# Residual additions and statistics moved off VectorE, the second expert mixture's first blocks set between the attention's last products, and dummy products ahead of three stretches

### What does this kernel compute?

```python
def _L0_attn_ref(x, ...):                     # 8 heads of 16, sparse attention
    scores = einsum('bhqd,bhkd->bhqk', Q, K) * scale
    thr = top_k(scores, k)[0][..., k - 1:k]   # k = 25 of 256
    probs = softmax(where(scores >= thr, scores, -inf))
    attn = einsum('bhqk,bhkd->bhqd', probs, V)
    ...
    return mixed @ Wo.T + bo

def _L0_ffn_ref(x, ...):                      # 8 experts, 2 of them per row
    weights, sel = top_k(x @ gate_w, k=2)
    h = swiglu(x @ dense_1_w.T + dense_1_b)   # then dense_2_w, weighted sum
    ...
x = x + 0.5 * _L0_ffn_ref(_layernorm(x), ...)
x = x + _L0_attn_ref(_layernorm(x), ...)
x = x + 0.5 * _L0_ffn_ref(_layernorm(x), ...)
...
```

### What does the change do?

Three things are done. In the attention, each sequence but the last has x added in PSUM by a product with the identity, and ScalarE instead of VectorE writes the sum to x; the statistics of two of the second mixture's three parts are summed on ScalarE (a copy and a square with accumulation), with the variance on GpSimd. At the border to S1, the third part's norm, routing and scatters are placed one step earlier, its scatters all inside the attention's steps; the first three blocks' transposes and two blocks' first products stand between the last PT and PV products, ahead of the last sequence's output products. TensorE also runs products of ones (128 x 128, bf16) whose result is not used: 28 and 40 ahead of the first mixture, 24 ahead of the last attention step. Sizes and waits of the rest stay.

```diff
+        def pe_busy(e, n, to):
+            for _ in range(n):
+                e.matmul(to[:, 0:P], ones16[:, :], ones16[:, :], start=True, stop=True)
...
                 e.matmul(ebank(b)[:, t * P:t * P + P], aT[:, t * P:t * P + P], wo1, start=False, stop=False)
+                if b < B - 1:
+                    e.matmul(ebank(b)[:, t * P:t * P + P], cst("ident"), x[:, b * S + t * P:b * S + t * P + P],
+                             start=False, stop=False)
...
-        RANK_A0 = {32: 0, 48: 1, 58: 2}
+        RANK_A0 = {32: 0, 48: 1, 57: 2}
...
-        SCATTER_A0 |= {59: (16, 18), 60: (18, 19), 61: (19, 21), 62: (21, 22)}
-        SCATTERED_A0 = 22
+        SCATTER_A0 |= {58 + n: (16 + 2 * n, 18 + 2 * n) for n in range(4)}
...
+                if a == 8 * B - 2:
+                    e.wait_ge(A["c"], scores(8 * B))
+                    pe_busy(e, 24, bank[5])
+            e.wait_ge(A["x"], B - 1)
+            e.wait_ge(M["off"], S1.off_done())
+            pe_block_T(e, S1, 0)
+            pe_a0_PT(e, 8 * B - 1)
             pe_a0_PV(e, 8 * B - 2)
-            pe_a0_PT(e, 8 * B - 1)
+            pe_block_T(e, S1, 1)
             pe_a0_PV(e, 8 * B - 1)
+            e.wait_ge(A["c"], scores(8 * B))
+            pe_block_first(e, S1, 0)
+            pe_block_T(e, S1, 2)
+            e.wait_ge(A["pT"], 8 * B)
+            pe_block_first(e, S1, 1)
...
         def tensor_program(e):
+            e.wait_ge(s_mhalf, 1)
+            pe_busy(e, 28, bank[7])
             e.wait_ge(s_ld[0], 16)
             e.wait_ge(s_set, 5)
             e.matmul(bank[0][:, 0:1], jrow[:, :], cst("ident", 0, 1), start=True, stop=True).then_inc(s_row, 1)
+            pe_busy(e, 40, bank[7])
             e.wait_ge(s_setup, 2)
...
-            e.wait_ge(M["off"], S1.off_done())
+            e.wait_ge(A["nrm"], 2 * B)
             pe_a0_aT(e, B - 1)
...
-            pe_blocks(e, S1, pe_beside_s1)
+            pe_blocks(e, S1, pe_beside_s1, 0)
...
+        def act_a0_x(e, b):
+            e.wait_ge(A["o"], b + 1)
+            e.activation(x[:, b * S:b * S + S], ebank(b)[:, 0:S], ACT.Copy).then_inc(A["x"], 1)
+        def act_sums(e, m):
...
+            for t in range(CT):
+                i = e.activation(xnS[:, m.tile(t)], x[:, m.tile(t)], ACT.Copy, scale=-1.0 / D,
+                                 accum_out=mvM[m.q % 4][:, 2 * t:2 * t + 1])
+        def act_squares(e, m):
...
-            if 2 <= b <= 6 and r == 0:
-                dve_a0_x(e, b - 2)
-                yield
-            elif b >= 6 and r == 7:
-                dve_a0_x(e, b - 1)
-                yield
-            if a in NORM_A0:
+            if a in NORM_A0 and NORM_A0[a] == 2:
                 yield from stats_steps(e, S1.parts[NORM_A0[a]])
                 yield
...
+        def pool_var(e, m):
+            e.wait_ge(R["stats"], 2 * m.q + 2)
+            e.tensor_scalar(rstdM[m.q % 4][:, CT:], statsM[m.q % 4][:, 0:CT], 1.0 / D, LN_EPS, ALU.mult,
+                            ALU.add).then_inc(R["mv"], 1)
...
-            pool_scatter(e, S1, SCATTERED_A0)
```

More of the change, by code:

```diff
@@ L264, in hid @@
             def hid(self, b, s, a):
-                m = 4 + 2 * (b % 2) + s if self.glu else 4 + b % 2
+                m = 4 + 2 * ((b - self.first) % 2) + s if self.glu else 4 + b % 2
                 return bank[m][:, a * BS:a * BS + BS]
@@ L279, in hid @@
             def hid(self, j, s):
-                return bank[4 + 2 * (j % 2) + s if self.glu else 4 + (j + 2) % 4]
+                return bank[4 + 2 * ((j + self.i) % 2) + s if self.glu else 4 + (j + 2) % 4]
         D0 = Dense(0, Part(0, 0, 0, 3, 0), 0)
@@ L607, in pe_beside_s0 @@
                 pe_a0_S(e, LEAD)
[L611 to L615, removed]
-        RANK_A0 = {32: 0, 48: 1, 58: 2}
+        NORM_A0 = {24: 0, 40: 1, 54: 2}
+        T_A0 = {25: 0, 41: 1, 55: 2}
+        LOGITS_A0 = {26: 0, 42: 1, 56: 2}
+        TOP_A0 = {27: 0, 43: 1, 56: 2}
+        CHOICE_A0 = {28: 0, 44: 1, 56: 2}
+        RANK_A0 = {32: 0, 48: 1, 57: 2}
+        SUMS_A0 = {}
         SCATTER_A0 = {33 + n: (n, n + 1) for n in range(8)}
         SCATTER_A0 |= {49 + n: (8 + n, 9 + n) for n in range(8)}
-        SCATTER_A0 |= {59: (16, 18), 60: (18, 19), 61: (19, 21), 62: (21, 22)}
-        SCATTERED_A0 = 22
+        SCATTER_A0 |= {58 + n: (16 + 2 * n, 18 + 2 * n) for n in range(4)}
         def pe_a0(e):
@@ L1058, in act_block_store, with act_blocks @@
                         ysb[b % YSLOTS][:, :]).then_inc(s_ys[b % YSLOTS], 16)
-        def act_blocks(e, g, beside):
-            for n in range(-AHEAD_T, NBLK + 1):
+        def act_blocks(e, g, beside, start=-AHEAD_T):
+            for n in range(start, NBLK + 1):
                 if n + AHEAD_T < NBLK:
@@ L1170, in act_a0_pT, with act_a0_sums, act_a0_squares @@
             e.activation(pT[:, a % 2 * 2 * S:(a % 2 + 1) * 2 * S], bank[6 + a % 2][:, :], ACT.Copy).then_inc(A["pT"], 1)
+        def act_a0_x(e, b):
+            e.wait_ge(A["o"], b + 1)
+            e.activation(x[:, b * S:b * S + S], ebank(b)[:, 0:S], ACT.Copy).then_inc(A["x"], 1)
+        def act_a0_sums(e, b):
+            e.wait_ge(M["x"], 2 * (b - 1))
+            after(e, A["nmr"], 2 * b)
+            for t in range(2):
+                i = e.activation(xn[:, (2 + t) * P:(3 + t) * P], x[:, b * S + t * P:b * S + t * P + P], ACT.Copy, scale=-1.0 / D,
+                                 accum_out=mv[:, t:t + 1])
+            i.then_inc(A["stats"], 1)
+        def act_a0_squares(e, b):
+            e.wait_ge(A["stats"], 2 * b - 2)
+            for t in range(2):
+                i = e.activation(xn[:, (2 + t) * P:(3 + t) * P], x[:, b * S + t * P:b * S + t * P + P], ACT.Square, bias=mv[:, t:t + 1],
+                                 accum_out=mv[:, 2 + t:3 + t])
+            i.then_inc(A["stats"], 1)
+        def act_sums(e, m):
+            e.wait_ge(A["x"], 2 * (m.c + 1))
+            after(e, R["xn"], m.q - 3)
+            after(e, s_sc, 16 * 2 * GT * m.scattered)
+            for t in range(CT):
+                i = e.activation(xnS[:, m.tile(t)], x[:, m.tile(t)], ACT.Copy, scale=-1.0 / D,
+                                 accum_out=mvM[m.q % 4][:, 2 * t:2 * t + 1])
+            i.then_inc(R["stats"], 1)
+        def act_squares(e, m):
+            e.wait_ge(R["stats"], 2 * m.q + 1)
+            for t in range(CT):
+                i = e.activation(xnS[:, m.tile(t)], x[:, m.tile(t)], ACT.Square, bias=mvM[m.q % 4][:, 2 * t:2 * t + 1],
+                                 accum_out=statsM[m.q % 4][:, t:t + 1])
+            i.then_inc(R["stats"], 1)
         def act_a0_aT(e, b):
@@ L1206, in act_a0 @@
                 b, r = a // 8, a % 8
+                if a == 8 * B - 1:
+                    act_a0_pT(e, a - 1)
                 if a >= 2:
@@ L1210, in act_a0 @@
                     act_a0_c(e, a + 3)
-                if a >= 1:
+                if 1 <= a < 8 * B - 1:
                     act_a0_pT(e, a - 1)
@@ L1229, in act_a0 @@
                         act_a0_gate(e, b + 1)
+                if b > 0 and r == 5:
+                    act_a0_x(e, b - 1)
+                if a + 2 in SUMS_A0:
+                    act_a0_sums(e, SUMS_A0[a + 2])
+                elif a + 1 in SUMS_A0:
+                    act_a0_squares(e, SUMS_A0[a + 1])
+                if a + 2 in NORM_A0 and NORM_A0[a + 2] < 2:
+                    act_sums(e, S1.parts[NORM_A0[a + 2]])
+                elif a + 1 in NORM_A0 and NORM_A0[a + 1] < 2:
+                    act_squares(e, S1.parts[NORM_A0[a + 1]])
                 if r == 7:
@@ L1241, in act_a0 @@
                     act_th(e, S1.parts[TOP_A0[a]])
+            e.preload_act_table_set("silu_and_others")
+            act_block_T(e, S1, 0)
             act_a0_pT(e, 8 * B - 1)
+            act_block_T(e, S1, 1)
+            act_block_first(e, S1, 0)
+            act_block_T(e, S1, 2)
+            act_block_first(e, S1, 1)
         def act_a1_xT(e, c):
@@ L1399, in scalar_program @@
             act_a0(e)
-            e.preload_act_table_set("silu_and_others")
             act_a0_aT(e, B - 1)
-            act_blocks(e, S1, act_beside_s1)
+            act_blocks(e, S1, act_beside_s1, 0)
             act_dense(e, D1, act_beside_d1, 1)
@@ L1719, in dve_setup @@
         def dve_setup(e):
+            e.memset(ones16[:, :], 1.0)
             e.memset(mhalf[:, :], -0.5).then_inc(s_mhalf, 1)
-            e.memset(ones16[:, :], 1.0)
             e.wait_ge(s_ld[0], 16)
@@ L2212, in pool_gather @@
                 e.indirect_dma_start(yg[:, y:y + D], None, ys[:, :], at(posg[g.p], g.order[t], k)).then_inc(s_g[t % GY], 16)
+        def pool_var(e, m):
+            e.wait_ge(R["stats"], 2 * m.q + 2)
+            e.tensor_scalar(rstdM[m.q % 4][:, CT:], statsM[m.q % 4][:, 0:CT], 1.0 / D, LN_EPS, ALU.mult,
+                            ALU.add).then_inc(R["mv"], 1)
         def pool_a0_rstd(e, b):
+            if b in SUMS_A0.values():
+                e.wait_ge(A["stats"], 2 * b - 1)
```

(8 more changed lines are left out.)

### What does the profiler show before the change?

How to read it: one execution, slowest core, us unless ns; L and a number is a source line. 1 busy time by engine, 2 the same in 40 slices (tenths; PEclk the granted TensorE clock), 3 DMA queues, 4 the chain that set the end, 5 groups by cost and what they waited for, 6 DMA issues and landing times.

```text
span 1035.4 us, 18279 instructions
## 1 busy us (share of the span) xinstructions
PE 950.7 (92%) x5092; PEld 728.5 (70%) x5092; DVE 780.0 (75%) x3092; ACT 576.5 (56%) x1313; POOL 460.0 (44%) x538
## 2 busy tenths in 40 slices
PE   5989988999899998976999999989999999988993
PEld 3668866778687787756896677866666666667872
DVE  5865899999989999996455974547878786875233
ACT  3447754554555544532765554877767767663541
POOL 2630069987667857856003753013702040052044
PEclk9999965555555555555999999999999999999997
DMA  9966413000410000004675315630100000005852
GB/s 306 316 229 204 137 37 140 16 14 11 89 15 11 11 1 6 14 9 130 203 228 175 102 50 160 203 105 21 42 1 1 1 22 1 1 30 158 252 172 71
DMA packets 63460, 95.66 MB, mean 92 GB/s; under 512 B 12144, under 2 KB 41984, under 8 KB 63232
## 3 DMA queue, kind: packets, MB, share of 16 engines
q1 hardware_dynamic: 46272, 71.94, 23.3%
q0 software_dynamic: 6144, 12.60, 4.0%
q10 hardware_dynamic: 10944, 9.97, 2.9%
HBM read 69.94 MB, written 30.83 MB: 97 GB/s over the span
## 4 chain that ended last, share of the span: by engine, by line
PE 38%; issue 3%; DVE 3%; SPq 3%; POOL 2%; ACT 2%; DMA 1%; ACTq 0%; POOLq 0%; DVEq 0%
PE bank L805 8%; PE bank L409 5%; PE bank L790 5%; PE bank L366 4%; PE bank L378 4%; PE bank L422 4%; PE bank L780 3%; PE bank L774 2%; POOL xsc L2196 2%; PE bank L397 1%; SPq L2347 1%; SPq L2352 1%; SPq L2366 1%; SPq L2344 1%; PE bank L323 1%
## 5 line engine op out<-in xcount | busy, mean ns | idle before, releaser
L2212 POOL DMA_INDIRECT yg<-ys,posg x96 | 95.6, 996 | 141.8 <-PE bank L366 92.7
L1823 DVE MAX8 vb<-sg 128x8 f32<-128x256 f32 x384 | 143.3, 412 | 0.0
L1853 POOL TENSOR_SCALAR vb<-sS,vb 128x256 f32<-128x256 f32 x126 | 115.9, 934 | 51.9 <-DVE vb L1823 51.9
L2196 POOL DMA_INDIRECT xsc<-xnS,posu x96 | 97.2, 1013 | 47.5 <-issue 24.5
L556 PEld LDWEIGHTS bank<-kn,qn 128*128 128x128 f32 x512 | 112.2, 321 | 1.5 <-ACT qn L1170 1.5
L409 PE MATMUL bank<-xbT,ws 128*128 128x256 f32 x456 | 113.0, 384 | 0.0
L556 PE MATMUL bank<-kn,qn 128*128 128x17 f32 x512 | 106.5, 349 | 1.0 <-ACT qn L1170 1.0
L1164 ACT ACTIVATE hb<-sS,negm 128x256 f32<-128x256 f32 x128 | 57.9, 502 | 87.7 <-POOL negm L2228 86.6
L1825 DVE MATCH_REPLACE8 sg<-vb,sg 128x256 f32<-128x256 f32 x256 | 102.7, 408 | 0.0
L1859 POOL TENSOR_TENSOR hb<-vb,hb 128x512 f32<-128x512 f32 x63 | 80.1, 1272 | 42.8 <-ACT hb L1164 33.5
L366 PE MATMUL bank<-xnT,ws 128*128 128x512 f32 x192 | 93.8, 618 | 0.8 <-ACT xnT L978 0.8
(11 more groups left out here) (225 smaller groups left out, 1922.1 us busy)
## 6 DMA issues: line engine op xcount, KB each, us to landing
ws<-tab_m SPq DMA_DIRECT2D x46, 450.0 KB, 3.8
ws<-tab_m SPq DMA_DIRECT2D x54, 321.0 KB, 3.4
xb<-xsc SPq DMA_DIRECT2D x76, 128.0 KB, 2.9
ys<-ysb ACTq DMA_DIRECT2D x76, 128.0 KB, 3.4
xsc<-qn SPq DMA_DIRECT2D x3, 2048.0 KB, 16.2
pk<-packed SPq DMA_DIRECT2D x1, 3209.0 KB, 10.8
tab_m<-packed SPq DMA_DIRECT2D x5, 512.0 KB
ws<-packed SPq DMA_DIRECT2D x8, 256.0 KB, 4.4
```

Of the source, the lines that this page charges most:

```text
L1823: e.max(m8s[:, m:m + 8], s).then_inc(A["tk"], 1)
L1853: i = e.tensor_scalar(msk[:, n * S:n * S + S], sS[:, s:s + S], m[:, n, TOPK - 1:TOPK], None, ALU.is_ge)
L2196: e.indirect_dma_start(xsc[:, :], at(posu[g.p], t, k), xnS[:, g.tile(t)], None).then_inc(s_sc, 16)
L2212: e.indirect_dma_start(yg[:, y:y + D], None, ys[:, :], at(posg[g.p], g.order[t], k)).then_inc(s_g[t % GY], 16)
```

### What were the times without the change?

| what | value |
|---|---|
| median of 3 executions | 1037.69 us (1037.02 to 1040.68) |
| the profiled execution, its time and its span | 1037.26 us, 1035.4 us |
| busy in the span | PE 950.7, DVE 780.0, ACT 576.5, POOL 460.0 us |
| 0 to 50 us | PE 38.93, DVE 34.28 us busy, DMA share 0.94 |
| 300 to 400 us (attention) | DVE 96.37, PE 95.75, POOL 73.61, ACT 52.54 us busy, granted clock 0.52 |
| 485 to 490 us (border) | PE 3.64, DVE 0.50, POOL 0.00 us busy, granted clock 0.50 |
| 495 to 500 us | PE 5.00 us busy, granted clock 1.00 |
| first mixture's 24 scatters on GpSimd | first starts at 31.59 us, last at 61.67 us |
| S0's first transposed block on TensorE | 70.80 us |

### Did it help?

Change in run time: +0.65%.

The kernel became slower: 1043.01 us in the median of 10 executions (1041.71 to 1048.73), against 1037.28 us before (1036.04 to 1040.68). The ratio is 1.0065, with a 95% interval of 1.0044 to 1.0086. The profiled execution took 1043.09 us with a span of 1041.3 us; the span before was 1035.4 us.

The account below looks back on a forecast made before the run. VectorE was taken to bound the attention, and TensorE at half speed the start and border. Gains of 6, 3.5 and 4.5 us sum to 14 us, from 1037.7 to about 1024 us, range 1017 to 1032.5 us.

Parts of the forecast that it names:

- VectorE sets the pace of the attention, and what leaves it shortens the path by 6 us: Attention, 150 to 480 us: VectorE is 96 us busy in 100; additions, row statistics and small operations leaving it save 6 us.
- ScalarE is half idle: Attention: ScalarE, which takes over the writes of x, was said to be half idle; no time was put on it.
- The start, 3.5 us: Before the first mixture: products of ones raise the clock by 12 us, half-speed products shrink from nine to five microseconds; 3.5 us kept.
- The border, 4.5 us: Border to S1: first two blocks' products fill a wait at raised clock, 3.62 us becoming about 1.9; with transposes, 4.5 us gained.
- The strongest way to the other side: TensorE's identity products take over attention's pace (some 6 us), ones leave clock low, delay transposes 2 us: near 1040 us; slower: 0.04.

### Why was the prediction wrong?

The forecast was 1024 us, 14 us faster; measured was 1043.01 us, 5.7 us slower (ratio 1.0065, 1.0044 to 1.0086). The main cause is a new wait in the sparse attention: moving the write of sequence 5's x to ScalarE, and the third part's statistics from step 55 to step 54, makes VectorE stand idle for 7.1 us, until ScalarE, still at step 53, has written x. With the same kernel, but those statistics taken from a chunk that is long complete, the wait was gone and the time was 1037.6 us, 5.4 us less and the same as before (ratio 0.9997, 0.9982 to 1.0013).

- **VectorE sets the pace of the attention, and what leaves it shortens the path by 6 us.** The first half holds: its searches have no idle before them in either trace. The second half is the step that failed. The work did go, 5.9 us of busy time up to step 53 and 4.7 us with overlaps counted once, but step 53 started 1.7 us later relative to step 15. The operations that combine the first mixture's rows cost 2.7 us more, as GpSimd's mask products came 1.5 to 2.7 us later in three steps and held one of them up each time (up to 1.32 us instead of 0.33 us). VectorE's waits for the attention's value products (PV) grew by 2.7 us and those for ScalarE's tanh by 1.7 us, while one wait shrank by 1.5 us. Then came the 7.1 us wait. The additions that left took 0.41 us each in the mean; the prediction priced the moved work by its own length, and not by where it let VectorE arrive, nor by what VectorE would then have to wait for. With the additions and two parts' statistics moved alone, and border and start as before, the kernel took 1040.27 us (ratio 1.0032, 1.0014 to 1.0049), where the same step would have had about 1031.5 us.
- **ScalarE is half idle.** The prediction says no more of the engine that takes the writes. It is half idle (583.6 us busy of 1041.3 us), but in order and a step behind: its write of x stood behind a PSUM copy that waited 3.67 us for TensorE. An idle share says nothing of when a result is ready.
- **The step earlier.** The prediction did not price the move of the third part's norm to an earlier step at all. With that norm and its scatters put back to the step of before, the wait fell to 1.6 us and the last search started 3.2 us earlier, but the scatters ended later, TensorE stood 3.59 us at the first block's transpose, and the kernel took 1041.99 us. The earlier step and the woven border belong together, and the late x makes the earlier step costly.
- **The start, 3.5 us.** The clock rose as forecast: the first mixture's first four products took 1.96 us instead of 3.75 us. The steps that failed are that TensorE sets the pace there and that the scatters lead to the first block. The second chunk's normed rows came only at 16.2 us; TensorE waited 2.10 us for them, fell back to half speed and was no longer ahead at the third chunk. The last scatter started 0.83 us earlier than before and the first block 0.11 us, as TensorE came to it from products that had waited for VectorE and not for the scatters. Without any product of ones the kernel took 1042.77 us, no different.
- **The border, 4.5 us.** The order changed as forecast, but the clock did not hold: after the 24 products of ones TensorE waited 3.08 us for GpSimd's mask, and the first block's products took 3.76 us at a granted clock of 0.50, where the prediction had 1.9 us. From the last search to the third block 0.9 us were gained. Nothing shows a part of the products of ones in that: with none of them the same stretch was 0.75 us shorter still, in one trace each. The new order was not run by itself.
- **The strongest way to the other side**, 1040 us, came near the measured time by another path, which is luck. It named TensorE's identity products as the new pace, with a clock left low by the products of ones. The identity products did hold up the transposes behind them (0.86 us at step 15), and by way of ScalarE's exponentials GpSimd's mask, which held up VectorE; no run moves them by themselves. The larger loss was one wait for ScalarE, which was not named.

The terms add up: -0.1 us to step 15, +6.4 us to step 63, -0.9 us at the border, and the last 0.5 us to the span's 5.9 us come later in the kernel and are not traced here.

### What carries over to other kernels?

When a small operation moves from the pacing engine to one with more room, first ask at which step that engine is when the result is wanted: engines that run in order and a step behind turn 0.4 us of saved work into microseconds of waiting. Look at who reads the result next and how far ahead of the new writer that reader runs. In this case a clock that was up behind dummy products was down again after a wait of TensorE, of 2.10 us at the start and 3.08 us at the border, so look whether the work behind them is ready before adding any. An order that depends on early data has to be moved together with what makes the data early.

### What was not expected of the hardware?

A VectorE operation with two SBUF inputs that started just behind a GpSimd product of SBUF operands lasted until that product had ended: 1.32, 1.18 and 1.15 us instead of 0.33 us, each ending 0.14 to 0.16 us after it. Inside a GpSimd TENSOR_SCALAR, which reads SBUF too, one took 0.33 us. VectorE came to these operations at the same point of its step as before; the GpSimd product, behind work added to TensorE and ScalarE, had moved onto them.

TensorE's clock rose from half to full behind 68 short bf16 products at the start and fell again to half behind a wait of 2.10 us, and at the border it fell behind one of 3.08 us. The Trainium skill, "TensorE: Matmul & The Clock Gate", section "What's actually happening", has "the default state is throttled, and activity releases the throttle"; both falls agree.
